# Layer 0's later gate passes on GpSimd between the gather groups, two modulations on VectorE, and 39 and 47 expert tiles

**Profiler page.** The page is one execution under the profiler, slowest core; times in us unless marked ns, Lnnn a source line. Parts: engine busy times, 40 slices in busy tenths (PEclk is TensorE's granted clock), DMA queues, the critical chain, the costliest instruction groups (busy, mean ns, idle before and its releaser), DMA issues. The chain is left out here.

```text
span 1170.6 us, 23852 instructions
## 1 busy us (share of the span) xinstructions
PE 1043.1 (89%) x9071; PEld 502.3 (43%) x9072; DVE 933.0 (80%) x1464; ACT 788.7 (67%) x1539; POOL 325.8 (28%) x464
## 2 busy tenths in 40 slices
PE   6897699467778999999999999999999989999897
PEld 4786599443332222222222222222222239767655
DVE  7976454259879999999999999999999908756446
ACT  4543333124446999999999999999999984535321
POOL 4732345767740000000000000000000007056464
PEclk9998899778886999999999999999999999899899
DMA  7011266224841011110111001110110000713313
GB/s 241 1 37 37 87 195 200 64 73 140 193 161 56 3 29 30 30 29 3 30 30 29 18 15 30 30 29 4 29 30 3 2 3 14 196 37 96 84 51 96
DMA packets 61159, 72.20 MB, mean 62 GB/s; under 512 B 9940, under 2 KB 40020, under 8 KB 60536
## 3 DMA queue, kind: packets, MB, share of 16 engines
q1 hardware_dynamic: 56184, 60.70, 19.3%
q0 software_dynamic: 4864, 10.00, 3.4%
HBM read 45.41 MB, written 25.18 MB: 60 GB/s over the span
## 5 line engine op out<-in xcount | busy, mean ns | idle before, releaser
L1488 DVE TENSOR_REDUCE mx<-p_psA 128x1 f32<-128x1024 f32 x492 | 563.2, 1217 | 11.4 <-PE p_psA L1656 11.0
L1589 ACT ACTIVATE h<-p_psS 128x512 f32<-128x512 f32 x984 | 527.5, 596 | 36.7 <-PE p_psS L1712 22.0
L1743 PE MATMUL p_acc<-h,p_V 128*32 128x256 f32 x4096 | 326.1, 392 | 14.1 <-ACT attn L1567 13.4
L1712 PE MATMUL p_psS<-Q,K 51*128 51x512 bf16 x984 | 302.5, 384 | 0.6 <-DMA Q<-m_rows 0.5
L1656 PE MATMUL p_psA<-K,Q 48*128 48x512 bf16 x984 | 299.4, 385 | 2.6 <-DVE mx L1488 1.7
L1743 PEld LDWEIGHTS p_acc<-h,p_V 128*32 128x32 f32 x4096 | 83.0, 108 | 208.4 <-ACT h L1589 104.6
L1393 POOL TENSOR_TENSOR mr<-zeros,mx 128x16 f32<-128x16 f32 x32 | 7.1, 222 | 542.7 <-DVE mx L1488 533.4
L1656 PEld LDWEIGHTS p_psA<-K,Q 48*128 48x128 bf16 x984 | 54.5, 94 | 207.8 <-DVE mx L1488 162.3
L1712 PEld LDWEIGHTS p_psS<-Q,K 51*128 51x128 bf16 x984 | 60.0, 93 | 11.1 <-ACT h L1589 9.4
L1074 DVE TENSOR_TENSOR f_h<-f_bank,b 128x512 f32<-128x512 f32 x40 | 27.7, 692 | 41.8 <-PE f_bank L1142 39.8
L1034 ACT ACTIVATE f_h1T<-f_h 128x512 f32<-128x512 f32 x40 | 25.1, 628 | 30.9 <-DVE f_h L1074 30.9
(11 more groups left out here) (367 smaller groups left out, 1535.3 us busy)
## 6 DMA issues: line engine op xcount, KB each, us to landing
f_w<-in_w SPq DMA_DIRECT2D x40, 256.0 KB, 3.4
Q<-q_rows SPq DMA_DIRECT2D x32, 192.0 KB, 4.7
K<-k_rows SPq DMA_DIRECT2D x32, 192.0 KB, 5.1
result<-f_shared_kept SPq DMA_DIRECT2D x11, 256.0 KB, 2.4
result<-f_y SPq DMA_DIRECT2D x10, 256.0 KB, 3.7
hrows<-h SPq DMA_DIRECT2D x4, 516.0 KB, 7.9
x<-in_x SPq DMA_DIRECT2D x4, 512.0 KB, 5.3
w<-in_w SPq DMA_DIRECT2D x1, 2048.0 KB, 9.2
```

Of the source, the lines that this page charges most:

```text
L1488: dve.tensor_reduce(mx[v % 2][:, h, qt:qt + 1], psA[t][:], AX.X, ALU.max).then_inc(a_max, 1)
L1589: act.activation(pt[s % 2][:, head_at(s, j), :], psS[k % 3][:], ACT.Exp, scale=INV_SCALE).then_inc(s_out, 1)
L1712: pe.matmul(psS[k % 3][:], K[g % NBUF][rows, h // 2, kc * P:(kc + 1) * P], Q[g % NBUF][rows, h // 2, half * 512:(half + 1) * 512], start=T ...
L1743: mm = pe.matmul(acc[VW * h:VW * (h + 1), cols], V[:, v0 + h * (HD + 1):v0 + h * (HD + 1) + VW], pt[s % 2][:, h, cols], start=(kc == 0 and ...
```

**Timings so far.**

| what | value |
|---|---|
| median of three runs | 1176.05 us |
| the profiled execution's own time | 1173.27 us |
| its span in the profile | 1170.6 us |
| busy: TensorE (PE) | 1043.1 us, 89% |
| busy: VectorE (DVE) | 933.0 us, 80% |
| busy: ScalarE (ACT) | 788.7 us, 67% |
| busy: GpSimd (POOL) | 325.8 us, 28% |
| granted TensorE clock, mean | 0.953 |

**Task.**

```python
mod = (_silu(c) @ wmod).reshape(4, 6, 1, -1)
sa, ca, ga, sb, cb, gb = (mod[:, i] for i in range(6))
ga = (2 * (ga >= 0) - 1) * jnp.maximum(jnp.abs(ga), 0.25)
gb = (2 * (gb >= 0) - 1) * jnp.maximum(jnp.abs(gb), 0.25)
h = _layernorm(x) * (1 + ca) + sa
x = x + ga * attention(h)
h = _layernorm(x) * (1 + cb) + sb
x = x + gb * experts(h)     # argmax of the router picks one expert per token
```

**Patch.** Layer 0's and layer 1's gate passes that stood behind the last gather of layer 0 are split into pieces, which `gates(q)` puts ahead of the waits of gather groups 4 to 9; one gate's last three passes stay behind the gathers. The wait between the first and the second group is gone. The front's last modulation moves from GpSimd to VectorE, and the one before it to a later place on VectorE. Loops run over `NR` tiles, 39 in layer 0 and 47 in layer 1, which is as many as 4096 tokens can fill.

```diff
@@ front, GpSimd
-                last = M.h[:, tiles_of(B - 1), :]
-                pool.wait_ge(t_mm, at["hT", B - 1, 1] + 1)
-                link(pool.tensor_tensor(last, last, M.mod[:, 0, B - 1, CB * P:(CB + 1) * P].unsqueeze(1).to_broadcast([P, TB, P]), ALU.mult))
-                pool.tensor_tensor(last, last, M.mod[:, 0, B - 1, SB * P:(SB + 1) * P].unsqueeze(1).to_broadcast([P, TB, P]),
-                                   ALU.add).then_inc(h_ready, 1)
@@ front, VectorE
+                    if 1 <= b < B - 1:
+                        modulate(b - 1)
                     if b == B:
+                        modulate(B - 2)
                         dve.tensor_copy(M.trib[:], M.tri[:])
                         dve.tensor_copy(M.laneb[:], M.lane[:])
-                    if 1 <= b < B:
-                        modulate(b - 1)
+                        modulate(B - 1)
@@ both expert phases
+def most_tiles(experts):
+
+    return (B * L - experts) // P + experts
...
+    E, NS, NR = E0, NS0, most_tiles(E0)
@@ layer 0's experts, GpSimd
+                def gates(q):
+
+                    if q == 4:
+                        gate_signs(pool, link, M, tmp, 0, GB)
+                    elif q == 5:
+                        gate_sizes(pool, link, M, tmp, 0, GB)
+                        gate_bounded(pool, link, M, tmp, 0, GB)
+                    elif q == 6:
+                        pool.wait_ge(mod_out, B)
+                        gate_signs(pool, link, M, tmp, 1, GA)
+                    elif q == 7:
+                        gate_sizes(pool, link, M, tmp, 1, GA)
+                    elif q == 8:
+                        gate_bounded(pool, link, M, tmp, 1, GA)
+                        cb = M.mod[:, 1, :, CB * P:(CB + 1) * P]
+                        link(pool.tensor_scalar(cb, cb, 1.0, None, ALU.add))
+                    elif q == 9:
+                        gate_signs(pool, link, M, tmp, 1, GB)
...
-                for k in range(NS):
+                for k in range(NR):
                     q = k // GT
                     if k % GT == 0:
-                        if q == 1:
-                            for s in first:
-                                pool.wait_ge(s, 16)
-                        elif q >= 2:
+                        gates(q)
+                        if q >= 2:
                             pool.wait_ge(got[q - 1], 16 * GT)
...
-                bounded_gate_on(pool, link, M, tmp, 0, GB)
-                pool.wait_ge(mod_out, B)
-                cb = M.mod[:, 1, :, CB * P:(CB + 1) * P]
-                link(pool.tensor_scalar(cb, cb, 1.0, None, ALU.add))
-                bounded_gate_on(pool, link, M, tmp, 1, GA)
-                bounded_gate_on(pool, link, M, tmp, 1, GB)
+                gate_sizes(pool, link, M, tmp, 1, GB)
+                gate_bounded(pool, link, M, tmp, 1, GB)
```

More of the change, by code:

```diff
@@ L126, in ends_apart, with gate_signs, gate_sizes, gate_bounded @@
     body(B - 1, False)
-def bounded_gate_on(eng, link, M, tmp, l, g):
[L132 to L137, removed]
+def gate_signs(eng, link, M, tmp, l, g):
+    s = tmp[:, 0:B, :]
+    link(eng.tensor_scalar(s, M.mod[:, l, :, g * P:(g + 1) * P], 0.0, 2.0, ALU.is_ge, ALU.mult))
+    link(eng.tensor_scalar(s, s, -1.0, None, ALU.add))
+def gate_sizes(eng, link, M, tmp, l, g):
+    s, a = tmp[:, 0:B, :], tmp[:, B:2 * B, :]
+    link(eng.tensor_tensor(a, s, M.mod[:, l, :, g * P:(g + 1) * P], ALU.mult))
+    link(eng.tensor_scalar(a, a, 0.25, None, ALU.max))
+def gate_bounded(eng, link, M, tmp, l, g):
+    link(eng.tensor_tensor(M.mod[:, l, :, g * P:(g + 1) * P], tmp[:, 0:B, :], tmp[:, B:2 * B, :], ALU.mult))
+def bounded_gate_on(eng, link, M, tmp, l, g):
+    gate_signs(eng, link, M, tmp, l, g)
+    gate_sizes(eng, link, M, tmp, l, g)
+    gate_bounded(eng, link, M, tmp, l, g)
 def variance_and_mean(dve, link, M, tiles, var_ready, sign=1.0):
@@ L909 @@
 RUN = 2
+def most_tiles(experts):
+    return (B * L - experts) // P + experts
 def phase_ffn0(nc, D, M):
-    E, NS = E0, NS0
+    E, NS, NR = E0, NS0, most_tiles(E0)
     with Names(nc, "f0_") as n:
@@ L958, in store_rows @@
                 def store_rows(q):
-                    sp.wait_ge(y_ready, (q + 1) * GT)
-                    sp.dma_start(rows_out[:, q * GT:(q + 1) * GT, :], y[q % 2][:]).then_inc(put[q % 2], 16)
+                    end = min((q + 1) * GT, NR)
+                    sp.wait_ge(y_ready, end)
+                    sp.dma_start(rows_out[:, q * GT:end, :], y[q % 2][:, 0:end - q * GT, :]).then_inc(put[q % 2], 16)
                 sp.wait_ge(disp.expert_ready, 1)
-                for j in range(NS):
+                for j in range(NR):
                     weights(j)
@@ L967, in _ @@
                         store_rows(j // GT - 2)
-                store_rows(NS // GT - 2)
+                for q in range(NR // GT - 2, NS // GT - 1):
+                    store_rows(q)
                 store_rows(NS // GT - 1)
@@ L993, in _ @@
                         in_offset=bass.IndirectOffsetOnAxis(ap=M.gidx[:, k:k + 1], axis=0)).then_inc(first[k] if q == 0 else got[q], 16)
-                bounded_gate_on(pool, link, M, tmp, 0, GB)
-                pool.wait_ge(mod_out, B)
-                cb = M.mod[:, 1, :, CB * P:(CB + 1) * P]
-                link(pool.tensor_scalar(cb, cb, 1.0, None, ALU.add))
-                bounded_gate_on(pool, link, M, tmp, 1, GA)
-                bounded_gate_on(pool, link, M, tmp, 1, GB)
+                gate_sizes(pool, link, M, tmp, 1, GB)
+                gate_bounded(pool, link, M, tmp, 1, GB)
                 for s in first:
                     pool.wait_ge(s, 16)
-                for s in got[1:]:
-                    pool.wait_ge(s, 16 * GT)
+                for q in range(1, NS // GT):
+                    pool.wait_ge(got[q], 16 * min(GT, NR - q * GT))
             @block.scalar
@@ L1018, in _ @@
                 modulated(3)
-                for k in range(NS + 2):
+                for k in range(NR + 2):
                     q = k // GT
@@ L1023, in _ @@
                         act.activation(xT[0][:, k, :], psX[k % 2][:, 0:P], ACT.Copy).then_inc(x0T_ready, 1)
-                    elif k < NS and k % GT == 0:
+                    elif k < NR and k % GT == 0:
                         act.wait_ge(x_T, q)
@@ L1028, in _ @@
                         act.activation(xT[q % 2][:].rearrange("p t e -> p (t e)"), psX[q % 2][:], ACT.Copy).then_inc(xT_ready, 1)
-                    if 2 <= k < NS + 2:
+                    if 2 <= k < NR + 2:
                         j = k - 2
@@ L1064, in _ @@
                 expert = {}
-                for k in range(NS + LAG_Y):
-                    if 1 <= k < NS + 1:
+                for k in range(NR + LAG_Y):
+                    if 1 <= k < NR + 1:
                         j = k - 1
@@ L1111, in _ @@
                 keep_clock(pe, M, mod_ps[0], 16)
-                for k in range(NS + LAG_Y):
+                for k in range(NR + LAG_Y):
                     q = k // GT
-                    if k < NS and k % GT == 0:
+                    if k < NR and k % GT == 0:
                         fetch(nc, M, mybir.EngineType.PE, expert, k, E)
@@ L1120, in _ @@
                         pe.transpose(psX[k % 2][:, 0:P], row_tile(k), M.ident[:]).then_inc(x0_T, 1)
-                    elif k < NS and k % GT == 0:
-                        pe.wait_ge(got[q], 16 * GT)
+                    elif k < NR and k % GT == 0:
+                        pe.wait_ge(got[q], 16 * min(GT, NR - k))
                         if q <= 2:
@@ L1126, in _ @@
                             pe.wait_ge(xT_ready, q - 2)
-                        for t in range(GT):
+                        for t in range(min(GT, NR - k)):
                             mm = pe.transpose(psX[q % 2][:, t * P:(t + 1) * P], row_tile(k + t), M.ident[:])
                         mm.then_inc(x_T, 1)
-                    if 1 <= k < NS + 1:
+                    if 1 <= k < NR + 1:
                         j = k - 1
@@ L2028, in phase_ffn1 @@
 def phase_ffn1(nc, D, M):
-    E, NS, NC = E1, NS1, 2 * B
+    E, NS, NR, NC = E1, NS1, most_tiles(E1), 2 * B
     with Names(nc, "f1_") as n:
@@ L2092, in _ @@
                     sp.dma_start(rows_out[:, q * GT:(q + 1) * GT, :], y[q % 2]).then_inc(stored[q % 2], 16)
[L2093 to L2096, removed]
+                sp.wait_ge(y_ready, NR - 1)
+                sp.dma_start(rows_out[:, LAST * GT:NR - 1, :], y[LAST % 2][:, 0:NR - 1 - LAST * GT, :]).then_inc(stored[LAST % 2], 16)
+                sp.wait_ge(y_ready, NR)
+                sp.dma_start(rows_out[:, NR - 1:NR, :], y[LAST % 2][:, NR - 1 - LAST * GT:NR - LAST * GT, :]).then_inc(last_stored, 16)
                 for c in range(NC):
@@ L2184, in _ @@
                         act.activation(sg[j % 2][:], ps1[j % 2][:, 0:F1], ACT.Silu, scale=weight(j)).then_inc(silu_done, 1)
-                    if LAG_T <= k < NS + LAG_T:
+                    if LAG_T <= k < NR + LAG_T:
                         j = k - LAG_T
@@ L2253, in _ @@
```

(14 more changed lines are left out.)

**Estimate beforehand.** GpSimd's last gate pass, at 229.10 us, was taken to bound layer 0's expert phase. Work ending at 214.7, stored by some 217, gave 12 us; layer 1 added 1: 13 us, so 1163 us, range 1158 to 1169.

**Outcome.** Run time went down by 1.6%.

The changed kernel takes 1156.95 us (median of four runs, 1156.77 to 1158.10), beside 1177.58 us (1174.93 to 1180.68) for the kernel before: a ratio of 0.9836, 95% interval 0.9803 to 0.9869, which is 15.4 to 23.2 us. The executions of the kernel before scatter more than those of the changed one.

A forecast was written before the change was run, and what follows sets the result against it.

The forecast's parts named there:

- GpSimd closes the phase, and the experts are done long before: Layer 0's expert phase: GpSimd's sixteen gate passes end it at 229.10 us, while TensorE is through at 218.96.
- The pieces nearly fit into the landings and cost 1 us: Layer 0's gather groups: pieces of 3.1 and 4.7 us fill pauses of 3.18 us, adding about 1 us to the chain.
- the strongest way to slower: Landings stall under the gate passes: 13 passes lengthen the gather chain by 20 us, about 1182 us; slower had chance 0.04.
- The last bias and the store's landing take 3.5 us, and the same hand-over follows: End of layer 0's experts: about 3.5 us from 214.7 to some 217, then an unchanged hand-over to the next phase.
- The front gives 1.5 us: Front before layer 0's experts: its last modulation on VectorE, not GpSimd, pulls the expert work forward by 1.5 us.
- The second gather group comes 2 us earlier: Layer 0's gathers: the second group no longer waits 2.26 us for the first, estimated at 2 us.
- One tile fewer in layer 0 gives 1.8 us: Layer 0's experts: 16 matmuls fewer, half of the 32 that took 3.79 us, save 1.8 us.
- One tile fewer in layer 1 gives 1 us: Layer 1's experts: one tile fewer saves about 1 us, the price of one gather (0.94 us).

**Why the prediction was nearly right, and which steps missed.**

The main cause of the measured outcome is that GpSimd no longer ends layer 0's expert phase. Before, its last gate pass ended 100.04 us after the first gather and the next phase started at 103.89; with the passes between the gather groups they end at 80.24 and the next phase starts at 92.85. Moving the passes alone brought 8.28 of these 11.04 us; everything but the passes brought 2.37 in this stretch. By the medians of the whole kernel, beside 1174.09 us, the passes alone brought 5.88 us (1168.21) and all the rest without them 7.70 (1166.39); taking the passes back out of the changed kernel cost 9.44. So the passes are the largest single part of the gain, and not all of it.

The prediction named this mechanism and forecast 13 us and 1163 us. Measured were 1156.95 us, 1.05 us below the low end of its range (1158 to 1169). In the profiled executions the phase behind layer 0's experts starts 12.98 us earlier, where the prediction had 12, and everything behind its start takes 2.52 us less, where it had 1: 15.5 us of span. That the medians lie 20.6 us apart, and not 16.3 as the two profiled executions do, comes of the kernel before: its profiled execution was 4.3 us below the median of its four runs, and all its runs lay between 1168.30 and 1180.68 us. Part of the miss is therefore scatter.

- *GpSimd closes the phase, and the experts are done long before.* Right, by the two experiments just told.
- *The pieces nearly fit into the landings and cost 1 us.* Missed. From group 3 to group 9 (counted from 0) the gathers took 51.95 to 52.86 us with the pieces and 44.11 to 49.25 without, so 2.7 us more where they come closest. The three-pass piece and the first two-pass piece end after the landing (the next gather starts 0.27 us after them); behind the other two-pass pieces the group still waits 0.54 to 0.96 us for the landing, which comes later than without a piece (group 6 starts 4.40 us behind the last gather of group 5 in place of 3.75); why it does is not shown. TensorE ended at 216.91 and not at 214.7. Without any gate passes the next phase came 0.8 to 2.7 us earlier. Nor did the strongest way to slower come true, in which the chain grows by all 20 us of the pieces.
- *The last bias and the store's landing take 3.5 us, and the same hand-over follows.* Missed, in the other direction. The 3.85 us between GpSimd's last pass and the next phase belong to a phase that GpSimd ends: 3.77 and 3.78 us in the two runs with the passes at the end. When the last store ends the phase, only 2.62 us pass from VectorE's last bias to the next phase, the landing included. In the run with the passes moved alone it was 2.85. From TensorE's end it was 3.06 us, where the prediction put 3.5 for the store and 3.85 for the hand-over. Its sum has a slip too: 214.7 and 3.5 make 218.2, and not its 217; with 218.2 the time would have been some 1164 us. The short hand-over made up for the late end of TensorE and for the slip: the next phase was forecast for some 221 (217 and 3.85) and started at 219.97. That these two agree so well is luck.
- *The front gives 1.5 us.* The direction was right, the size not. From VectorE's last variance instruction to the router's first it is 9.61 us in place of 12.14 (9.61 or 9.62 in all five executions with the changed front, 12.14 and 12.27 in the two with the old one). Besides the modulation, GpSimd's power pass became shorter, since VectorE's modulation no longer runs beside it. In the kernel before (timelines of GpSimd and VectorE) it takes 2.57 us, where the same pass takes 1.67 at 84.84:

```profile
84.84 1.67 POOL L289 TENSOR_TENSOR rstd<-ln_v,half 128x8 f32<-128x8 f32 x1
...
97.50 2.57 POOL L289 TENSOR_TENSOR rstd<-ln_v,half 128x8 f32<-128x8 f32 x1 [10.39 <-DVE ln_v L343]
```

```profile
97.33 1.22 DVE L417 TENSOR_TENSOR h<-h,mod 128x1024 f32<-128x1024 f32 x1
```

  and in the changed kernel (timeline of GpSimd):

```profile
98.11 1.67 POOL L305 TENSOR_TENSOR rstd<-ln_v,half 128x8 f32<-128x8 f32 x1 [8.72 <-DVE ln_v L354]
```

  The Trainium skill, SBUF — State Buffer, "Who interferes with whom", states that a VectorE instruction with two SBUF inputs contends with a GpSimd instruction that reads SBUF. The trace agrees in its 0.90 us: VectorE's modulation, which has two such inputs, ran from 97.33.
- *The second gather group comes 2 us earlier.* Counted from the first gather, its turning on TensorE started at 12.50 us in place of 13.57, so 1.1 us (0.5 to 1.2 in the five executions without the wait); the wait for the landing before the third group grew from 1.87 to 2.73 us.
- *One tile fewer in layer 0 gives 1.8 us.* Held: from the turning of the last group to TensorE's end 10.37 us in place of 12.32, 1.95 less.
- *One tile fewer in layer 1 gives 1 us.* The stretch from layer 1's first gather to the shared expert's first product was 2.35 us shorter. A 48th tile put back cost 1.05 us in the trace. The kernel before also had a stretch at TensorE's lower clock behind its last wait for gathers, where pairs of matmuls took 1.06 to 1.21 us in place of 0.60: the granted clock was 0.86 over the 25 us there and 0.93 over the same stretch after (windows of TensorE and the other engines, the kernel before and then the changed one; the third number from the end is the clock).

```profile
1085.00:1110.00 25.00, 21.28 (x109) 16.86 (x109) 12.73 (x43) 9.56 (x36) 10.82 (x12) 0.86 0.31 87
```

```profile
1071.00:1096.00 25.00, 20.11 (x105) 15.50 (x106) 12.29 (x41) 9.11 (x34) 10.39 (x11) 0.93 0.32 91
```

  With 48 tiles put back that stretch did not return, and with 47 it stood in two of four executions. So the tile gave what was forecast, and the rest, about 1.26 us, was chance; why the stretch appears in some executions stays open.

**What to carry to other kernels.**

When a phase ends for all engines together, look for the engine that ends it last and at what it does there: work with no consumer in the phase can stand in the same engine's waits. Price such a piece against the wait that it fills, and expect the chain to grow even where the piece is shorter; what that costs is what the engine behind the chain then waits. Read the hand-over for the engine that will come last after the change, not for the one that comes last now.

**What the runs showed of the hardware.**

- A phase that GpSimd ends hands over 3.77 to 3.85 us after GpSimd's last pass (three executions), whether thirteen waits follow that pass or one; where GpSimd was long done and the last store was left, 2.62 to 2.85 us passed from the last bias to the next phase (four executions).
- The same gathers, without passes between them, took 44.11 to 49.25 us from group 3 to group 9 in four executions; a single trace prices such a chain no better than that.
- GpSimd's power pass of 128x8 took 1.67 us alone (five executions) and 2.57 and 2.58 us beside VectorE's modulation (two).
- TensorE's clock was at its lower level behind the last wait for layer 1's gathers (2.23 to 3.43 us) in four of seven executions, and not in the other three, whose waits were 2.29 to 2.39 us.
